# On-chip buffers of a fused decoder layer laid out anew: TensorE's operands at multiples of 2048 bytes

**Profiler page.** The page is one execution under the profiler, slowest core; times in us unless marked ns, Lnnn a source line. Parts: engine busy times, 40 slices in busy tenths (PEclk is TensorE's granted clock), DMA queues, the critical chain, the costliest instruction groups (busy, mean ns, idle before and its releaser), DMA issues.

```text
span 602.0 us, 13570 instructions
## 1 busy us (share of the span) xinstructions
PE 540.3 (90%) x4818; PEld 480.0 (80%) x4818; DVE 384.6 (64%) x813; ACT 372.1 (62%) x1155; POOL 248.2 (41%) x245
## 2 busy tenths in 40 slices
PE   3679999999979767988999999999999999998875
PEld 3578878888869656967988988989888898897765
DVE  4777778777961457476386487477477567457555
ACT  3156566755674584387387577667657757847741
POOL 0665667566741240053143334334424423423430
PEclk9889999999999878998999999999999999999999
DMA  8211001000100400000000000000002000000001
GB/s 286 85 35 38 3 32 35 35 29 7 53 2 1 158 18 1 1 19 2 1 1 19 1 2 19 1 0 17 0 0 87 0 0 2 16 2 2 19 1 36
DMA packets 10854, 16.04 MB, mean 27 GB/s; under 512 B 704, under 2 KB 8640, under 8 KB 10816
## 3 DMA queue, kind: packets, MB, share of 16 engines
q1 hardware_dynamic: 10816, 15.54, 7.8%
HBM read 13.44 MB, written 2.10 MB: 26 GB/s over the span
## 4 chain that ended last, share of the span: by engine, by line
PE 53%; ACT 19%; DVE 15%; issue 10%; DMA 1%; POOL 1%; DVEq 0%; ACTq 0%; SPq 0%
ACT prob L727 11%; PE ps_p L362 9%; PE ps_p L364 8%; PE ps_p L363 8%; PE ps_o L405 6%; DVE prob L990 5%; PE ps_s L496 4%; PE ps_t L395 3%; DVE mx L994 3%; PE ps_s L445 3%; ACT probT L715 2%; PE ps_x L362 2%; DVE hTl L1167 2%; PE ps_x L363 2%; PE ps_x L364 2%
## 5 line engine op out<-in xcount | busy, mean ns | idle before, releaser
L727 ACT ACTIVATE prob<-prob,mx 128x128 f32<-128x128 f32 x384 | 149.1, 392 | 79.0 <-DVE mx L994 78.8
L1280 POOL TENSOR_TENSOR prob<-prob,rc 128x512 f32<-128x512 f32 x96 | 100.9, 1052 | 202.1 <-DVE rc L1003 202.1
L727 ACT ACTIVATION_READ_ACCUMULATOR prob<-prob,mx 128x1 f32 x384 | 73.1, 190 | 0.0
L994 DVE TENSOR_REDUCE mx<-prob 128x4 f32<-128x512 f32 x96 | 65.7, 684 | 2.5
L395 PE MATMUL ps_t<-const,prob 128*128 128x128 f32 x384 | 57.0, 282 | 7.5 <-POOL prob L1280 5.7
L715 ACT ACTIVATE probT<-ps_t 128x512 f32<-128x512 f32 x96 | 53.6, 594 | 15.8 <-PE ps_t L395 15.7
L1287 POOL TENSOR_TENSOR ropec<-ropec,ropes 128x256 f32<-128x256 f32 x64 | 47.3, 763 | 26.5 <-DVE ropes L1024 26.4
L395 PEld LDWEIGHTS ps_t<-const,prob 128*128 128x128 f32 x384 | 43.5, 143 | 15.6 <-POOL prob L1280 8.4
L1091 DVE COPY k_t<-ps_p 128x512 f32<-128x512 f32 x16 | 11.1, 691 | 61.9 <-PE ps_p L364 61.8
L1007 DVE TENSOR_TENSOR ol<-ps_o,oh 128x512 fp32r<-128x512 f32 x48 | 33.0, 688 | 26.8 <-ACT oh L715 26.8
L990 DVE TENSOR_TENSOR prob<-ps_s,mask_c 128x512 f32<-128x512 f32 x64 | 43.8, 684 | 6.9 <-PE ps_s L496 6.8
(11 more groups left out here) (154 smaller groups left out, 1706.2 us busy)
## 6 DMA issues: line engine op xcount, KB each, us to landing
stage<-wx SPq DMA_DIRECT2D x8, 512.0 KB, 3.3
craw<-ctxT SPq DMA_DIRECT2D x8, 256.0 KB, 2.9
out<-x_sb SPq DMA_DIRECT2D x8, 256.0 KB, 2.1
x_sb<-x SPq DMA_DIRECT2D x1, 1792.0 KB, 12.9
w1raw<-wqkv SPq DMA_DIRECT2D x3, 512.0 KB, 6.7
fraw<-wfcT SPq DMA_DIRECT2D x1, 1024.0 KB, 5.0
fraw<-wprojT SPq DMA_DIRECT2D x1, 1024.0 KB, 7.5
woraw<-wout SPq DMA_DIRECT2D x1, 512.0 KB, 8.4
```

Of the source, the lines that this page charges most:

```text
L727: last = nc.scalar.activation(p, p, ACT.Exp, bias=mx[:, t % 4, h:h + 1], accum_out=sm[:, t % 4, h:h + 1])
L994: nc.vector.tensor_reduce(mx[:, t % 4, :], four(prob[:, t % 4, :]), AX_X, ALU.max, negate=True).then_inc(ph.maxed, 1)
L1280: tt(p, p, bcast(rc[:, t % 4, :], P), ALU.mult).then_inc(ph.normed, 1)
```

**Starting point.**

| what | value |
|---|---|
| median of 3 runs | 604.76 us (604.39 to 606.0) |
| the profiled execution: its own time, its span | 603.74 us, 602.0 us |
| mean granted TensorE clock | 0.976 |
| busy: PE / PEld / DVE / ACT / POOL | 90% / 80% / 64% / 62% / 41% |
| chain that ended last | PE 53%, ACT 19%, DVE 15%, issue 10% |

**Task.**

```python
# x: 16 x 128 x 256, fp32; ctx: 16 x 128 x 256; FFN width 1024
x = x + attn(layernorm(x))            # 8 heads of 64, rope, causal window of 64
x = x + xattn(layernorm(x), ctx)      # 16 heads of 64, causal, K and V from ctx
x = x + ffn(layernorm(x))             # ternary W_fc, gelu, layernorm * w + b, ternary W_proj
# attn: softmax(q @ k.T / 8 + mask) @ v, then @ W_out
```

**Modification.** The small statistics (a few bytes each) lie together in front, then comes a pad to the next multiple of 2048 bytes, and behind it the large buffers in an order in which each that TensorE reads starts at such a multiple. Nothing that any engine computes, and no order, shape or wait, is different. The exception among TensorE's operands is the pair of the one small sum over the FFN's weights: ones_t starts at 1536 past a multiple, asum lies among the small ones.

Start of the buffers in bytes modulo 2048, added up from the sizes:

| buffers | before | after |
|---|---|---|
| const (cos, sin, identity) | 128 | 0 |
| xn, xh, xl | 1280 | 0 |
| prob, probT, oh, ol, g, stage (fh, fl) | 1632 | 0 |
| q_t, k_t, ropec, vA, vB, ch, cl, fn | 1952 | 0 |
| w1h, w1l, woh, wol, hTh, hTl, wfc, wpj, w2 | 64 | 0 |

```diff
+        mx = sb("mx", [P, 4, TH])
+        sm = sb("sm", [P, 4, TH])
+        rc = sb("rc", [P, 4, TH])
         lnb_col = sb("lnb_col", [P, FC])
...
+        small_x, small_f = Small(sb, "x"), Small(sb, "f")
+        nxt[0] += (-nxt[0]) % 2048
+        x_sb = sb("x_sb", [P, B, D])
+        r_const = region(3 * P * 4)
+        const = sb("const", [P, 3, P], at=r_const)
...
+        ones_t = sb("ones_t", [P, P])
+        mask_w = sb("mask_w", [P, TH, P], BF16)
+        mask_c = sb("mask_c", [P, TH, P], BF16)
+        norm_x = Norm(small_x, sb("xn", [P, NB, D]), sb("xh", [P, DC, GT], F32R), sb("xl", [P, DC, GT], F32R))
+        r_m = region(8192)
+        craw = sb("craw", [P, DC, GT], at=r_m)
+        ch = sb("ch", [P, DC, GT], F32R, at=r_m + 2048)
+        cl = sb("cl", [P, DC, GT], F32R, at=r_m + 4096)
+        r_stage = region(4096)
+        stage = sb("stage", [P, F], at=r_stage)
...
+        lnw_bc = sb("lnw_bc", [P, F])
+        r_prob = region(4 * TH * P * 4)
+        prob = sb("prob", [P, 4, TH * P], at=r_prob)
+        probT = sb("probT", [P, 2, TH * P])
+        oh = sb("oh", [P, NB, H2 // 2, P], F32R)
+        ol = sb("ol", [P, NB, H2 // 2, P], F32R)
...
         w2 = sb("w2", [P, 2, WP, F], F32R, at=r_2)
+        cs_q = sb("cs_q", [P, 2, P])
```

More of the change, by code:

```diff
@@ L44, with __init__ @@
 GAMMA_EPS = 1e-6
[L47 to L53, removed]
+class Small:
+    def __init__(self, sb, tag):
         self.stats = sb(tag + "_stats", [P, NB, 6])
@@ L57, in __init__ @@
         self.rstd = sb(tag + "_rstd", [P, NB])
+class Norm:
+    def __init__(self, small, xn, xh, xl):
+        self.xn = xn
+        self.xh = xh
+        self.xl = xl
+        self.stats = small.stats
+        self.mv = small.mv
+        self.vareps = small.vareps
+        self.rstd = small.rstd
 class Phase:
@@ L196, in sem @@
             return ctx.enter_context(nc.semaphore(name))
[L199 to L207, removed]
+        mx = sb("mx", [P, 4, TH])
+        sm = sb("sm", [P, 4, TH])
+        rc = sb("rc", [P, 4, TH])
         lnb_col = sb("lnb_col", [P, FC])
-        cb = sb("cb", [P, D], at=r_const)
         scratch = sb("scratch", [P, 1])
@@ L212, in decoder_program @@
         warm = sb("warm", [P, 1])
[L213 to L229, removed]
         gstats = sb("gstats", [P, NB, 2, 6])
@@ L237, in decoder_program @@
         nthr = sb("nthr", [P, 2])
+        small_x, small_f = Small(sb, "x"), Small(sb, "f")
[3 more added lines that the diff above has]
+        const = sb("const", [P, 3, P], at=r_const)
+        cos_t, sin_t, ident = const[:, 0, :], const[:, 1, :], const[:, 2, :]
+        cb = sb("cb", [P, D], at=r_const)
+        ones_t = sb("ones_t", [P, P])
[8 more added lines that the diff above has]
+        stage = sb("stage", [P, F], at=r_stage)
+        norm_f = Norm(small_f, sb("fn", [P, NB, D], at=r_m + 6144), sb("fh", [P, DC, GT], F32R, at=r_stage),
+                      sb("fl", [P, DC, GT], F32R, at=r_stage + 2048))
+        lnw_bc = sb("lnw_bc", [P, F])
+        r_prob = region(4 * TH * P * 4)
+        mask_raw = sb("mask_raw", [P, 2, P], at=r_prob)
+        prob = sb("prob", [P, 4, TH * P], at=r_prob)
+        probT = sb("probT", [P, 2, TH * P])
+        oh = sb("oh", [P, NB, H2 // 2, P], F32R)
+        ol = sb("ol", [P, NB, H2 // 2, P], F32R)
+        r_g = region(F * 4)
+        ropes = sb("ropes", [P, 2, 2, GT], at=r_g)
+        g = [sb("g0", [P, F], at=r_g), sb("g1", [P, F])]
         r_q = region(H2 // 2 * GT * 4)
@@ L247, in decoder_program @@
         vB = sb("vB", [P, NB, I2], at=r_v)
[L248 to L253, removed]
         r_1 = region(32768)
```

**Effect.** The kernel now needs 0.66% more time.

| what | before | changed |
|---|---|---|
| median of 6 runs | 604.68 us (604.30 to 606.03) | 609.11 us (608.12 to 609.66) |
| ratio, 95% interval | | 1.0066 (1.0051 to 1.0080) |
| the profiled execution: its own time, its span | 603.74 us, 602.0 us | 609.07 us, 607.3 us |
| mean granted TensorE clock of it | 0.976 | 0.968 |

The change makes the kernel slower by 0.66%. The first two lines of the changed kernel's page: only TensorE's busy time has moved, by 7.2 us for the matmuls (540.3 before) and 6.7 us for the weight loads (480.0 before); the other engines are within 0.4 us of before.

The account below looks back on a forecast made before the run. TensorE was taken as the bound, through its operand reads. Gains of 2.4, 4.6 and some 4 us made a ceiling of about 11 us; a little under half, 4.5 us, was counted on: 600.2 us, range 592 to 606.5.

Parts of the forecast that it names:

- TensorE bounds the kernel in the cross-attention and FFN stage, and the change acts only through the pitch of its matmuls: Cross-attention and FFN stage: TensorE busy 99% at full clock; only the time from one matmul to the next can change.
- The q projections go at 113.4 ns and the k projections at 119.8 ns because 256 divides the address of xh and only 32 divides that of ch: q and k projections: a moving operand's address that is no multiple of 128 costs about 6 ns a matmul, by inference.
- The FFN's product is slow because its moving operand lies at 64: FFN's product: its 119.3 ns a matmul was read as the cost of a moving operand at 64.
- A gain of 2.4 us in the k projections and up to 4.6 us in the output projections and the FFN's product: 384 k projections save 6.3 ns each; 832 output and FFN matmuls save 5.5 ns each, if the address is their cause.
- Some 4 us more in the products of 512 columns, the scores and the probabilities by v: Products with 512 columns, scores and probabilities by v: a possible further gain of some 4 us.
- The way to the other side, all operands at the same place, the q projections at 119.8 ns, 3.7 us more, about 608.5 us: Weight load and moving read meet in one memory part; 576 q and self-attention matmuls lose 6.4 ns; slower overall: chance 0.16.

Follow-up runs that it names:

- the last run: The changed kernel with weights 64 bytes further, oh and ol at 128 and wpj at 0 modulo 256, every pair 64 bytes apart: 600.26 us, ratio 0.9936 to the kernel before.

**Why the prediction was wrong.**

Forecast were 600.2 us (592 to 606.5) and a gain by over 0.3% as the likeliest (a chance of 0.58); measured were 609.11 us, 0.66% slower than before (interval 0.51 to 0.80%).

**Main cause.** The change puts the moving operand and the stationary operand that is loaded beside it, one of them the model's weights, at the same place modulo 2048 in every product with weights. With no distance between the two, the q and k projections start a 256-column matmul every 119.8 to 120.0 ns; the q projections, whose operands had a lucky distance before (xh at 1280, weights at 64, which is 64 bytes modulo 256), took 113.4 ns. Followed matmul by matmul through both traces, a step of the loop loses 0.29 us in the q projections, 0.07 us in the output projections and 0.01 us in the k projections, and gets some 0.1 us back in the products of 512 columns, of which part goes again in waits; the step went from 46.86 to 47.17 us. From 184 to 551 us such steps make 2.2 us; the self-attention stage before them lost 0.2 us. That the distance is the cause is shown: with every large buffer moved on by 1184 bytes, distances kept, the kernel took 607.62 us and the pitches stayed at 120 ns; with only the weights moved by 64 bytes it took 601.2 us and the q and k projections went at 113.5 and 113.2 ns. Both were run on one chip, and they differ by 1.1% and in nothing but where the buffers start; of these 6.4 us an estimated 1.6 go with the granted clock, whose mean over the runs was 0.969 and 0.973.

Point by point:

- *TensorE bounds the kernel in the cross-attention and FFN stage, and the change acts only through the pitch of its matmuls*: right for that stage. PE's share stayed at 99% and the other engines' work took what it took.
- *The q projections go at 113.4 ns and the k projections at 119.8 ns because 256 divides the address of xh and only 32 divides that of ch*: this step failed. The comparison was sound and its reading wrong: two things differ between the two, the address of the moving operand and its distance to the weights, and only the first was considered. With ch and cl at multiples of 2048 the k projections went at 120.0 ns. In the kernel before with only the weights moved, xh left where it was, the q projections rose to 118.7 ns.
- *The FFN's product is slow because its moving operand lies at 64*: failed with it. It went at 119.3 ns before and after, since both its operands lie in one region and moved together. Once its stationary operand lay 64 bytes (modulo 256) past the moving one, it went at 113.6 ns in most of its runs.
- *A gain of 2.4 us in the k projections and up to 4.6 us in the output projections and the FFN's product*: none of it came.
- *Some 4 us more in the products of 512 columns, the scores and the probabilities by v*: only the products of 512 columns gave something, about 0.1 us a step. The scores and the probabilities by v moved by less than 0.01 us a step.
- *The way to the other side, all operands at the same place, the q projections at 119.8 ns, 3.7 us more, about 608.5 us*: the pitches are what happened. The sum was too large, as the self-attention stage lost 0.2 us and not a third of the 3.7; that 608.5 lies near the measured 609.11 is in part luck, since about half of the loss is not the pitch's (see below). That load and moving read meet in one part of the memory is not shown: 128 and 160 bytes apart are nearly as slow as none. This way was given as the less likely mechanism, though the FFN's product was evidence for it: its operands lay at equal places before, and it was slow.

Of the 4.4 us between the medians, 2.4 us are thus accounted for by the pitch. The rest is put down to a lower granted clock, which is argued and not shown: the runs of the changed kernel have 0.968 to 0.971, the profiled one of before 0.976, the only run of it on that chip whose clock is known, and in the profiles two more stretches at 1.2 GHz, near 176 and 562 us, cost 1.0 and about 1.4 us. Both lie where PE has waits (PE is busy 15 to 18 of 20 us there). Within the runs of one kernel, 0.001 of mean clock goes with about 0.4 us. On a second chip, which ran both of these copies, the one with all buffers moved on had a mean of 0.969 over its four runs, beside 0.971 for the kernel before: 0.9 us of its 3.5 us, by estimate. At one clock, 0.970 to 0.972, two of its runs took 607.01 and 607.17 us, and those of the kernel before 602.73 to 605.26 us, so the layout costs some 3 us there without the clock's help. Whether the layout brings such stretches in, or whether they fell so by chance in few runs, is open; the kernel before with only its weights moved by 64 bytes, and the changed one with its weights moved by 128, had one near 174 us in their profiles and none near 562.

The Trainium skill says in "TensorE: Matmul & The Clock Gate", Step-by-step: "Loading the next tile's weights doesn't steal SBUF read bandwidth from the running matmul." Here the same fp32 matmuls of 256 columns, beside the same loads of 128, start every 113.2 or every 120.0 ns by the distance of their two operands alone, so the measurement decides that the overlap is not free at every placement; whether it is read bandwidth that is lost is not shown. The same page of the Trainium skill, in Back-to-back issue gap, gives N / 2.4 + 2.5 ns at 2.4 GHz for isolated matmuls, an estimate of 109 ns for 256 columns, and says that in a stream with weight loads both set the spacing; the trace agrees in that no distance tried here came below 113.

**What to carry to other kernels.**

Aligning all of TensorE's buffers alike is not a neutral choice: what counted here is the distance from the moving operand to the stationary one that is loaded beside it, and equal places were, with 160 bytes, the slowest of all that were tried. Where a stage is bound by fp32 matmuls of 256 columns, move one side by 64 bytes and measure: here one pad of 64 bytes ahead of the weights was worth 0.5% against the kernel before and 1.1% against the aligned layout. When two groups of rows differ in speed, list everything in which they differ, the operands' relation to each other too, before one of the differences is made the cause; and look for a third group that has the suspected value and isn't slow, or lacks it and is.

**What the runs showed of the hardware.**

The pitch of the 256-column matmuls at 2.4 GHz, by the start of the stationary minus that of the moving operand, modulo 256 bytes, read from the timelines of all seven kernels, each run of matmuls averaged from its second to its last. Modulo 256, since distances that differ by 256 gave the same: 320 and 64 modulo 512 both 113.5 ns (the q projections before, and with the changed kernel's weights moved by 64), 224 and 480 both 116.8.

| distance | pitch, ns | where |
|---|---|---|
| 0 | 118.6 to 120.0, most 119.3 or more | all products of the changed kernel, and of it moved by 1184 bytes |
| 32 | 118.0 to 118.7 | output projections before |
| 64 | 113.2 to 114.5, in some runs up to 117.9 | q projections before; q and k with the weights 64 further; every such product with all pairs put 64 apart |
| 128 | 117.6 to 120.0, most 118.4 to 118.8 | products of the changed kernel with the weights 128 further; q of the kernel before with the weights 64 further |
| 160 | 119.8 to 119.9 | k projections before |
| 192 | 117.7 to 117.8, in some runs 113.3 | output projections with the weights 64 further |
| 224 | 116.7 to 118.0 | k and output projections of the kernel before with the weights 64 further |

Two things were unexpected. At distances of 64 and 192 the same product has two pitches, 113.3 and 117.8 ns, and keeps one of them for most of its runs from start to end; some short runs pass from 117 to 113 ns behind their first three to five matmuls. Before the change the self-attention's projections went mostly at 113.5 ns for the first and third quarter of the columns and at 117.7 for the second and fourth. The quarters take turns between two PSUM banks, but so do those of the cross-attention's q projections, which in the loop all went at 113.5. Nor is it the address: the q projections of the first group, from the same buffers, went at 117.6 ns, and with the changed kernel's weights moved by 64 bytes the first quarter of self-attention went at 117.9 ns in three groups and at 113.7 in the next three. What picks one of the two was not found.

And the gain is not additive in the time. From the changed kernel to the one with its weights moved by 64 bytes, 6.4 ns off each of the 96 q and k projections took 0.61 us off the step, all of it on the path. The 0.25 us that the output projections and the FFN's product gave in the last run brought 0.1 us, since TensorE then waited 0.17 us longer for VectorE's addition of the FFN's result.

Transposes of 128 columns stayed at 109 ns when their distance went from 224 to 0. Matmuls of 512 columns in the cross-attention's v projections became faster, from 233 to 234 ns down to 229, when theirs went from 96 to 0. The score products had a distance of 0 in every kernel, so nothing is known of them.
